# Token attention in a fused graph and expert layer: four blocks interleaved, and its weights fetched in the stage before

### What is the reference?

```python
fx_mid = (x @ W_fx + b_fx).reshape(B, N, H, D).transpose(0, 2, 1, 3)     # H = 8, D = 64
slice_weights = jax.nn.softmax((x_mid @ W_slice + b_slice) / temp, axis=-1)
slice_norm = slice_weights.sum(axis=2)
slice_token = jnp.einsum('bhnc,bhng->bhgc', fx_mid, slice_weights)
slice_token = slice_token / (slice_norm[..., None] + 1e-05)
q = slice_token @ W_q
k = slice_token @ W_k
v = slice_token @ W_v
attn = jax.nn.softmax(jnp.einsum('bhgc,bhkc->bhgk', q, k) * SCALE, axis=-1)
out_slice = jnp.einsum('bhgk,bhkc->bhgc', attn, v)
out_x = jnp.einsum('bhgc,bhng->bhnc', out_slice, slice_weights)
out_x = out_x.transpose(0, 2, 1, 3).reshape(B, N, INNER)
return out_x @ W_out + b_out
```

### What does the change do?

The weights of token attention (`wfx`, `wout`, `bfx`, `qkv`) become buffers of the program, and their nine transfers are issued in the slice stage behind the loads of its own weights and of its first x tiles. VectorE zeroes `qkv` there too. In token attention every block has its own slice of each buffer and two banks (`first[k]`, `second[k]`), each step runs over all four blocks before the next step, and the hand-overs have one semaphore per step. The number of products and of copies stays; the divisor `den` is made once for all blocks.

```diff
@@ slice_tokens, sync @@
                 for b in range(1, X_IN):
                     load(b)
+                sp.dma_start(c.wfx[:, :, :], w["L0_ffn_W_fx"].rearrange("(c p) n -> p c n", p=P)).then_inc(c.token_weights_loaded, 16)
+                sp.dma_start(c.wout[:, :, :], w["L0_ffn_W_out"].rearrange("(k p) n -> p k n", p=P)).then_inc(c.token_weights_loaded, 16)
+                sp.dma_start(c.bfx[:, :], spread_row(w["L0_ffn_b_fx"], INNER)).then_inc(c.token_weights_loaded, 16)
+                for n, name in enumerate(("L0_ffn_W_q", "L0_ffn_W_k", "L0_ffn_W_v")):
+                    for h in range(2):
+                        sp.dma_start(c.qkv[h * FG:(h + 1) * FG, n, h * FG:(h + 1) * FG], w[name]).then_inc(c.token_weights_loaded, 16)
@@ slice_tokens, vector @@
                 v.memset(xn[:, :, D:D + 1], 1.0)
+                v.memset(c.qkv[:, :, :], 0.0)
                 v.memset(pair_slice[:, :], 0.0).then_inc(dv, 1)
@@ token_attention @@
+        first = [c.bank[2 * k] for k in range(NBK)]
+        second = [c.bank[2 * k + 1] for k in range(NBK)]
+        blocks = range(NBK)
@@ token_attention, tensor @@
+                pe.wait_ge(c.token_weights_loaded, 16 * 9)
+                for k in blocks:
                     for ch in range(2):
+                        op = t.transpose(first[k][:, ch * P:(ch + 1) * P], pooled_in[:, k, ch * P:(ch + 1) * P], c.ident[:, :])
+                    op.then_inc(pooled_turned, 1)
+                for k in blocks:
+                    pe.wait_ge(pt_made, k + 1)
                     for ch in range(2):
+                        op = t.matmul(second[k][:, 0:P], pt[:, k, ch * P:(ch + 1) * P], c.wfx[:, ch, k * P:(k + 1) * P], start=(ch == 0), stop=(ch == 1))
+                    op.then_inc(token_sums, 1)
+                for k in blocks:
+                    pe.wait_ge(tok_made, 3 * (k + 1))
+                    t.transpose(first[k][:, 0:P], tok[:, k, :], c.ident[:, :]).then_inc(tok_turned, 1)
+                for k in blocks:
+                    pe.wait_ge(tok_t_made, k + 1)
+                    t.matmul(second[k][:, 0:P], c.qkv[:, 0, :], tok_t[:, k, :], start=True, stop=True)
+                    t.matmul(second[k][:, P:2 * P], c.qkv[:, 1, :], tok_t[:, k, :], start=True, stop=True)
+                    t.matmul(second[k][:, 2 * P:3 * P], tok_t[:, k, :], c.qkv[:, 2, :], start=True, stop=True).then_inc(projected, 1)
+                for k in blocks:
+                    pe.wait_ge(qkv_made, k + 1)
+                    t.matmul(first[k][:, 0:P], qkv_out[:, k, 0, :], qkv_out[:, k, 1, :], start=True, stop=True).then_inc(scored, 1)
...
+                for k in blocks:
+                    pe.wait_ge(out_t_made, k + 1)
+                    t.matmul(second[k][:, 0:D], out_t[:, k, :], c.wout[:, k, :], start=True, stop=True).then_inc(combined, 1)
@@ token_attention, vector @@
+                for k in blocks:
+                    dve.wait_ge(scored, k + 1)
+                    v.tensor_tensor(s[:, k, :], first[k][:, 0:P], hide[:, :], ALU.add).then_inc(s_made, 1)
+                    dve.wait_ge(s_made, 3 * k + 1)
+                    v.tensor_reduce(mx[:, k:k + 1], s[:, k, :], AX.X, ALU.max).then_inc(s_made, 1)
+                    dve.wait_ge(s_made, 3 * k + 2)
+                    v.tensor_scalar(s[:, k, :], s[:, k, :], mx[:, k:k + 1], None, ALU.subtract).then_inc(s_made, 1)
+                for k in blocks:
+                    dve.wait_ge(exp_made, k + 1)
+                    v.tensor_reduce(total[:, k:k + 1], e[:, k, :], AX.X, ALU.add).then_inc(total_made, 1)
...
```

More of the change, by code:

```diff
@@ L1373, in token_attention @@
         NBK = INNER // P
[L1374 to L1377, removed]
         mask = sb("mask", [P, P])
@@ L1381, in token_attention @@
         half_col = sb("half_col", [P, 1])
[L1382 to L1393, removed]
@@ L1394, in token_attention @@
-        exp_made, inv_made, comb_made = sem("exp_made"), sem("inv_made"), sem("comb_made")
-        V, PV = 15, 7
+        pt = sb("pt", [P, NBK, D])
+        tok = sb("tok", [P, NBK, P])
+        tok_t = sb("tok_t", [P, NBK, P])
+        qkv_out = sb("qkv_out", [P, NBK, 3, P])
+        s = sb("s", [P, NBK, P])
+        mx = sb("mx", [P, NBK])
+        e = sb("e", [P, NBK, P])
+        total = sb("total", [P, NBK])
+        e_t = sb("e_t", [P, NBK, P])
+        out_t = sb("out_t", [P, NBK, P])
@@ new lines, in token_attention @@
+        den = sb("den", [P, NBK])
+        (masks, den_made, pooled_turned, pt_made, token_sums, tok_made, tok_turned, tok_t_made, projected, qkv_made, scored, s_made, exp_made, total_made,
+         e_made, e_turned, e_t_made, attended, out_t_made, combined, comb_made) = (sem(name) for name in (
+            "masks", "den_made", "pooled_turned", "pt_made", "token_sums", "tok_made", "tok_turned", "tok_t_made", "projected", "qkv_made", "scored", "s_made", "exp_made", "total_made",
+            "e_made", "e_turned", "e_t_made", "attended", "out_t_made", "combined", "comb_made"))
@@ L1408, in _ @@
             @block.tensor
             def _(pe):
-                pe.wait_ge(w_loaded, 16 * 9)
                 t = nc.tensor
-                for k in range(NBK):
-                    d0 = 4 + V * k
-                    pe.wait_ge(dv, d0)
+                pe.wait_ge(c.token_weights_loaded, 16 * 9)
+                for k in blocks:
                     for ch in range(2):
-                        op = t.transpose(c.bank[0][:, ch * P:(ch + 1) * P], pooled_in[:, k, ch * P:(ch + 1) * P], c.ident[:, :])
-                    op.then_inc(pv, 1)
-                    pe.wait_ge(dv, d0 + 1)
+                        op = t.transpose(first[k][:, ch * P:(ch + 1) * P], pooled_in[:, k, ch * P:(ch + 1) * P], c.ident[:, :])
+                    op.then_inc(pooled_turned, 1)
@@ new lines, in _ @@
+                for k in blocks:
+                    pe.wait_ge(qkv_made, k + 1)
+                    t.matmul(first[k][:, 0:P], qkv_out[:, k, 0, :], qkv_out[:, k, 1, :], start=True, stop=True).then_inc(scored, 1)
+                for k in blocks:
+                    pe.wait_ge(e_made, k + 1)
+                    t.transpose(second[k][:, 0:P], e[:, k, :], c.ident[:, :]).then_inc(e_turned, 1)
+                for k in blocks:
+                    pe.wait_ge(e_t_made, k + 1)
+                    t.matmul(first[k][:, 0:P], qkv_out[:, k, 2, :], e_t[:, k, :], start=True, stop=True).then_inc(attended, 1)
@@ L1437, in _ @@
+                for k in blocks:
+                    pe.wait_ge(out_t_made, k + 1)
+                    t.matmul(second[k][:, 0:D], out_t[:, k, :], c.wout[:, k, :], start=True, stop=True).then_inc(combined, 1)
             @block.scalar
             def _(act):
[L1439 to L1444, removed]
+                for k in blocks:
+                    act.wait_ge(s_made, 3 * (k + 1))
+                    nc.scalar.activation(e[:, k, :], s[:, k, :], ACT.Exp, scale=scale).then_inc(exp_made, 1)
@@ L1446, in _ @@
+                for k in blocks:
+                    act.wait_ge(combined, k + 1)
+                    nc.scalar.copy(w_comb[:, k, :], second[k][:, 0:D]).then_inc(comb_made, 1)
             @block.vector
@@ L1448, in _ @@
                 v = nc.vector
[L1449 to L1457, removed]
-                v.tensor_scalar(half_col[:, :], c.ramp_col[:, :], float(FG), None, ALU.is_ge)
-                chain(v.tensor_scalar(half_row[:, :], c.ramp_row[:, :], float(FG), None, ALU.is_ge))
-                chain(v.tensor_scalar(mask[:, :], half_row[:, :], half_col[:, 0:1], None, ALU.is_equal))
@@ L1461, in _ @@
[L1461 to L1482, removed]
-                    dve.wait_ge(exp_made, k + 1)
[L1484 to L1492, removed]
@@ new lines, in _ @@
+                v.tensor_scalar(half_col[:, :], c.ramp_col[:, :], float(FG), None, ALU.is_ge)
+                v.tensor_scalar(half_row[:, :], c.ramp_row[:, :], float(FG), None, ALU.is_ge).then_inc(masks, 1)
+                v.tensor_scalar(den[:, :], pooled_in[:, :, D], 1e-5, None, ALU.add).then_inc(den_made, 1)
+                dve.wait_ge(masks, 1)
+                v.tensor_scalar(mask[:, :], half_row[:, :], half_col[:, 0:1], None, ALU.is_equal).then_inc(masks, 1)
+                dve.wait_ge(den_made, 1)
@@ new lines, in _ @@
+                v.reciprocal(den[:, :], den[:, :]).then_inc(den_made, 1)
+                dve.wait_ge(masks, 2)
+                v.tensor_scalar(hide[:, :], mask[:, :], 1.0, BIG, ALU.subtract, ALU.mult).then_inc(masks, 1)
+                dve.wait_ge(c.token_weights_loaded, 16 * 9)
+                for k in blocks:
+                    dve.wait_ge(pooled_turned, k + 1)
+                    v.tensor_copy(pt[:, k, :], first[k][:, 0:D]).then_inc(pt_made, 1)
+                dve.wait_ge(den_made, 2)
@@ new lines, in _ @@
+                dve.wait_ge(masks, 3)
+                for k in blocks:
+                    dve.wait_ge(token_sums, k + 1)
```

(32 more changed lines are left out.)

### Where does the old version spend its time?

How to read it: one execution, slowest core, us unless ns; L and a number is a source line. 1 busy time by engine, 2 the same in 40 slices (tenths; PEclk the granted TensorE clock), 3 DMA queues, 4 the chain that set the end, 5 groups by cost and what they waited for, 6 DMA issues and landing times. The chain is left out here.

```text
span 6773.8 us, 103489 instructions
## 1 busy us (share of the span) xinstructions
PE 4811.7 (71%) x22475; PEld 3529.8 (52%) x22476; DVE 4364.0 (64%) x15680; ACT 2358.5 (35%) x4996; POOL 3885.8 (57%) x3787
## 2 busy tenths in 40 slices
PE   6677777777777549978846666666666656399998
PEld 5455554555555426747723333343333336388888
DVE  6676766667766668855556666666666668444444
ACT  5333333333333214524533323333233326222222
POOL 1777777777777420001167777777777746544444
PEclk8555555555555579979967777777777775599999
DMA  5222222222222352215534343333434338444444
GB/s 158 57 58 58 58 58 58 58 58 58 58 58 58 72 153 85 98 60 192 180 99 106 107 107 106 107 107 106 107 107 106 107 106 281 153 65 68 68 66 62
DMA packets 470546, 649.20 MB, mean 96 GB/s; under 512 B 116180, under 2 KB 355477, under 8 KB 470069
## 3 DMA queue, kind: packets, MB, share of 16 engines
q0 software_dynamic: 173680, 387.99, 24.5%
q1 hardware_dynamic: 296493, 257.73, 12.6%
HBM read 497.63 MB, written 147.77 MB: 95 GB/s over the span
## 5 line engine op out<-in xcount | busy, mean ns | idle before, releaser
L655 POOL DMA_INDIRECT ea_rows<-a_table,ea_src_now x1664 | 1608.9, 967 | 615.6 <-issue 470.6
L655 POOL DMA_INDIRECT eb_rows<-b_table,eb_src_now x1664 | 1601.1, 962 | 558.1 <-issue 476.2
L902 PE MATMUL bank<-ea_msg,ea_hot 128*128 128x136 f32 x3328 | 1135.4, 497 | 85.6 <-DVE ea_msg L779 83.6
L902 PE MATMUL bank<-eb_rows,eb_hot 128*128 128x257 f32 x3328 | 1069.1, 457 | 83.1 <-DVE eb_hot L783 82.1
L902 PEld LDWEIGHTS bank<-ea_msg,ea_hot 128*128 128x128 f32 x3328 | 880.7, 329 | 206.2 <-issue 104.0
L801 DVE TENSOR_TENSOR b_sums<-b_sums,bank 128x257 f32 x1664 | 703.7, 423 | 242.9 <-PE bank L902 201.9
L801 DVE TENSOR_TENSOR a_sums<-a_sums,bank 128x136 f32 x1664 | 489.2, 294 | 387.0 <-PE bank L902 347.0
L902 PEld LDWEIGHTS bank<-eb_rows,eb_hot 128*128 128x128 f32 x3328 | 583.8, 213 | 270.6 <-issue 111.6
L2227 POOL DMA_INDIRECT out<-ex_y,ex_token x212 | 350.8, 1655 | 523.7 <-DVE ex_y L2321 507.6
L783 DVE TENSOR_SCALAR eb_hot<-ramp_row,eb_place,eb_weight 128x128 f32<-128x128 f32 x1664 | 572.1, 366 | 22.4 <-ACT eb_weight L825 22.4
L812 ACT ACTIVATE eb_away<-bank,minus_ramp 128x512 f32<-128x512 f32 x416 | 285.8, 687 | 706.4 <-PE bank L849 706.4
(11 more groups left out here) (499 smaller groups left out, 8059.3 us busy)
## 6 DMA issues: line engine op xcount, KB each, us to landing
ex_xs<-routed SPq DMA_DIRECT2D x212, 129.5 KB, 2.0
ea_rows<-a_table,ea_src_now POOLq DMA_INDIRECT x1664
eb_rows<-b_table,eb_src_now POOLq DMA_INDIRECT x1664
swt<-st_swt SPq DMA_DIRECT2D x14, 1792.0 KB
hp_swt<-swt SPq DMA_DIRECT2D x14, 1792.0 KB
b_table<-hp_rows SPq DMA_DIRECT2D x14, 903.0 KB, 6.6
fr_h<-b_table SPq DMA_DIRECT2D x14, 903.0 KB, 9.5
gp_x<-x SPq DMA_DIRECT2D x14, 896.0 KB, 5.2
```

Of the source, the lines that this page charges most:

```text
L655: nc.gpsimd.indirect_dma_start(rows[:, p, s, :], None, table, bass.IndirectOffsetOnAxis(ap=src_now[:, p, s:s + 1], axis=0)).then_inc(gathe ...
L902: nc.tensor.matmul(ring[k % Q][:, 0:width], hot[:, k // Q % 2, k % Q, :], rhs, start=True, stop=True).then_inc(summed, 1)
```

### How long did it take before?

| what | value |
|---|---|
| time, median of 3 runs (lowest to highest) | 6774.43 us (6773.07 to 6788.35) |
| profiled execution: its own time | 6775.55 us |
| profiled execution: span | 6773.8 us |
| granted TensorE clock, mean of the span | 0.712 |
| TensorE (PE) busy | 4811.7 us, 71% |
| VectorE (DVE) busy | 4364.0 us, 64% |
| ScalarE (ACT) busy | 2358.5 us, 35% |
| GpSimd (POOL) busy | 3885.8 us, 57% |

### What was expected?

The prediction took token attention, 62.1 us alone between two barriers, to bound the gain: 6774.4 less 6.5 (early fetch), less 26 to 28 (interleaved chain), plus up to 1 (slice stage), about 6741 us, range 6732 to 6752.

### What happened to the run time?

The edit saved 0.59% of the run time.

| what | before | after |
|---|---|---|
| time, median (lowest to highest) | 6776.28 us (6773.07 to 6788.35) | 6737.55 us (6735.94 to 6743.52) |
| ratio to before, 95% interval | 1 | 0.9941 (0.9924 to 0.9958) |
| profiled execution, span | 6773.8 us | 6734.2 us |
| granted TensorE clock, mean of the span | 0.712 | 0.716 |

A forecast was written before the change was run, and what follows sets the result against it.

The forecast's parts named there:

- The stage stands alone between two barriers: Token attention, from the copy of pooled to the last copy into w_comb: 62.1 us, whatever it sheds the kernel should shed.
- The early fetch is worth 6.5 us: Start of token attention: TensorE waits about 8 us for weights; fetched in the slice stage, all but about 1.5 us goes.
- The change costs up to 1 us in the slice stage: Slice stage: a 0.4 us memset and 5 us of issuing on the queue, counted as up to 1 us.
- The danger that I named: Slice stage: moved transfers and buffers make each of 98 tiles about 0.6 us longer, costing 59 us; chance of slower 0.02.
- The four blocks abreast take about 28 us: Token attention's chain, 54.0 us for four blocks: filled waits bring about 28 us, 25 to 32, gaining 22 to 29.
- the best case: Token attention's chain of four blocks: 25 us at best, against about 28 expected and 32 at worst.
- I let the clock stay at 0.50: Token attention's chain: TensorE's granted clock left at 0.50, as TensorE still idles before the stage.
- TensorE's busy time of 28.5 us: Token attention's chain: TensorE busy 28.5 of 54.0 us; the interleaved chain was expected not much under that.
- VectorE's 18.8 us: Token attention's chain: VectorE's busy time; the chain was not expected to get down to it, as engines hand over by phases.

### Why was the prediction right, and which of its terms was mis-sized?

The kernel went from 6776.28 to 6737.55 us, near the forecast of 6741 and inside its range of 6732 to 6752. **The main cause is the interleaving of the four blocks of token attention.** With it alone, and the weights fetched as late as before, the stage (from the copy of `pooled` to the last copy into `w_comb`) took 30.0 us instead of 62.1, and the kernel 6745.92 us against 6778.52 in the same rounds. It works by filling waits: VectorE waited 31.2 us for TensorE and ScalarE inside the four blocks before, and 1.2 us after.

- *The stage stands alone between two barriers, so the kernel sheds what the stage sheds.* Right: the stage became 39.1 us shorter, the medians differ by 38.7 us, and the load that opens the next stage is issued 38.3 us earlier (3043.05 against 3004.77).
- *The early fetch is worth 6.5 us.* Near: with the fetch alone, and the blocks still one after another, the stage took 56.1 us, 6.0 less. In the whole change TensorE starts 7.0 us sooner, as the interleaved chain also begins beside the masks.
- *The change costs up to 1 us in the slice stage.* Near: the stage's first tile comes 0.4 us later against its first load, where the zeroing that was moved there takes 0.38 us; in three other kernels with the same early fetch it came 0.1, 1.1 and 1.2 us later. The 98 tiles take 396.9 us in both. The danger that I named, each tile 0.6 us longer by contention, did not come about.
- *The four blocks abreast take about 28 us, 25 at best, at a granted clock of 0.50.* This is the step that failed: they took 21.9 us at a mean clock of 0.77, below even the best case. Two things in it were off.
  - I let the clock stay at 0.50, because TensorE idles ahead of the stage. After 2.9 us in which TensorE was busy without a gap, it was 0.95, and then 1.00, the 2.4 GHz level. The idle time ahead was no hindrance: with 17 us of it instead of 10, in the interleaved kernel with the late fetch, the clock rose just the same. With the transposes of `tok`, the products of q, k and v and those of the scores made twice, which gives them about the time they would have once at half the clock, the chain took 25.1 us; so the clock was worth about 3 of the 6 us that I missed, by estimate. The Trainium skill, "TensorE: Matmul & The Clock Gate", section "What's actually happening", says of this clock that "the default state is throttled, and activity releases the throttle"; the trace agrees, with 0.50 in the serial chain and 1.00 in the densest piece of the interleaved one.
  - I took TensorE's busy time of 28.5 us as a near floor. It shrinks when products follow one another without a wait, and not by the clock alone: at 0.50 in both kernels the eight transposes of `pooled` were busy for 2.59 us in pairs and 1.94 us in a row, and the eight products with the softmax's result for 3.18 and 2.00 us. All 80 instructions together were busy for 15.57 us, with the faster clock in it. VectorE's 18.8 us was the better guide: VectorE paces the interleaved chain, with 16.5 us busy and 1.2 us of waits in 21.9; 2.5 us of the rest are products and copies behind its last step. The Trainium skill, "Perfetto Trace Analysis", section "Identifying the Most-Contended Engine", says that the busy share of matmuls is no good measure of how near TensorE is to its limit, "because pipelined PE instructions look smaller in the trace", and names the share of peak FLOPs and the busy share of weight loads instead. The trace agrees on the first: 2.59 against 1.94 us for the same transposes at the same clock. The weight loads' busy time moved too, from 18.25 to 12.89 us over the chain.
- The two errors did not cancel; they both made the forecast too slow. The kernel shed 38.7 us where 33.4 were forecast (6774.4 less 6741), and the smallest sum of the forecast's own terms is 6738.9 us (6774.4 less 6.5, less 29), above what was measured. (The sum also took 26 to 28 us off where a chain of 28 us gives 26, which would have made it 6742 to 6743 us.) The total held because the range was drawn wider than the terms. The forecast also started from a median of 6774.4 us, which a fourth execution of the kernel before raised to 6776.28; that brought the two totals 1.9 us closer, by luck.

That the gain is not a faster TensorE in disguise was shown by holding the clock up without interleaving: the serial chain, with idle transposes in TensorE's waits and a clock of 0.95 on average, still took 44.6 us, and VectorE still waited 23.4 us in it.

### What carries over to other kernels?

In a short stage that is a chain of small steps over independent blocks, every block pays the waits again; give each block its own buffers and banks and run every step over all blocks, and the chain can shrink towards the busy time of its slower engine, here from 54.0 us to 21.9 with VectorE busy for 16.5. For such a forecast sum the engine whose pace changes least (here VectorE, 18.8 to 16.5 us), and do not take TensorE's busy time in a chain with waits as a floor: here it fell from 28.5 to 15.6 us, as its products overlapped and its clock rose once the waits were gone. Weights of a stage behind a barrier are worth fetching in the stage ahead, if that one has transfer time to spare: here 6 us for 0.1 to 1.2.

### What was not expected of the hardware?

TensorE's granted clock changed several times within a chain of only 22 us: it was 0.50 in the first 2.9 us of transposes and products, in which TensorE was busy without a gap, 0.95 to 1.00 for the next 7.2 us, 0.88 while VectorE did scores and softmax and TensorE was busy for 0.9 of 4.4 us, then 0.50 for 2.6 us, and 0.67 on average over the last 4.8. The interleaved kernel with the late fetch shows nearly the same row of numbers (0.50, 0.98, 1.00, 0.86, 0.50, 0.68).

VectorE's steps also cost less when the next one doesn't depend on the one before. The timeline of the changed kernel, one block's three steps on `tok`, the next block's first, and four copies of the same kind:

```profile
2984.84 0.35 DVE L1467 SCALAR_TENSOR_TENSOR ta_tok<-ta_bfx,pooled,bank 128x128 f32<-128x128 f32 x1 [0.55 <-PE bank L1415]
2985.22 0.29 DVE L1469 TENSOR_SCALAR ta_tok<-ta_tok,ta_den 128x128 f32<-128x128 f32 x1
2985.54 0.29 DVE L1471 TENSOR_TENSOR ta_tok<-ta_tok,ta_mask 128x128 f32<-128x128 f32 x1
2985.75 0.34 DVE L1467 SCALAR_TENSOR_TENSOR ta_tok<-ta_bfx,pooled,bank 128x128 f32<-128x128 f32 x1
...
2988.47 0.88 DVE L1474 COPY ta_tok_t<-bank 128x128 f32<-128x128 f32 x4
```

A step that needs the one before starts 0.32 to 0.38 us after that one's start; one of another block starts after 0.21 us, while the step before is still shown as running. Four copies of about 0.28 us each in a row take 0.88 us. The 56 steps of the chain that both kernels have were busy for about 17.5 us in the serial chain (18.80 less 1.27 for the eight steps of the divisor) and for 15.78 us in the interleaved kernel with the late fetch, where masks and divisor lie ahead of the chain.
